# Exponentials computed twice on ScalarE in place of a cast on VectorE

**Trace summary.** The page is one execution under the profiler, slowest core; times in us unless marked ns, Lnnn a source line. Parts: engine busy times, 40 slices in busy tenths (PEclk is TensorE's granted clock), DMA queues, the critical chain, the costliest instruction groups (busy, mean ns, idle before and its releaser), DMA issues. The chain is left out here.

```text
span 1249.0 us, 18761 instructions
## 1 busy us (share of the span) xinstructions
PE 1135.2 (91%) x6232; PEld 972.9 (78%) x6232; DVE 810.0 (65%) x1081; ACT 457.1 (37%) x610; POOL 556.9 (45%) x259
## 2 busy tenths in 40 slices
PE   3999998889999999999999999998659999999996
PEld 2999997778887788788887888886447888888874
DVE  6554421677878887788778877878755555555542
ACT  5221110144534454444444454445532222222220
POOL 5111001056665555656665665566432435344331
PEclk9999998799999999999999999999788999999998
DMA  7556434544345444544454444334793433424100
GB/s 236 165 130 173 109 91 134 156 123 127 98 123 146 123 102 116 148 119 106 131 138 120 105 134 128 91 90 160 176 266 93 141 110 115 136 84 140 44 35 34
DMA packets 156929, 156.06 MB, mean 125 GB/s; under 512 B 86560, under 2 KB 142112, under 8 KB 154832
## 3 DMA queue, kind: packets, MB, share of 16 engines
q1 hardware_dynamic: 152816, 140.75, 41.7%
q0 software_dynamic: 4064, 14.68, 3.5%
HBM read 99.03 MB, written 37.39 MB: 109 GB/s over the span
## 5 line engine op out<-in xcount | busy, mean ns | idle before, releaser
L720 DVE TENSOR_REDUCE a_row_max<-a_ps 112x2 f32<-112x750 f32 x248 | 232.2, 936 | 118.9 <-PE a_ps L584 117.4
L824 POOL TENSOR_TENSOR p_buf<-a_p_f,p_buf 125x1344 fp32r<-125x1344 f32 x60 | 184.9, 3081 | 183.8 <-DVE p_buf L743 183.8
L836 ACT ACTIVATE a_p_f<-b_ps 125x1344 f32<-125x1344 f32 x128 | 165.6, 1294 | 204.7 <-PE b_ps L597 201.0
L824 POOL TENSOR_TENSOR a_p_lo<-a_p_f,p_buf 125x1344 fp32r<-125x1344 f32 x60 | 184.9, 3082 | 96.8 <-DVE p_buf L743 96.8
L584 PE MATMUL a_ps<-a_k_st,a_q_st 96*112 96x376 f32 x496 | 134.0, 352 | 40.6 <-DVE a_row_max L720 39.6
L611 PE MATMUL o_ps<-p_buf,a_v_st 125*66 125x448 f32 x384 | 142.3, 370 | 4.5 <-POOL p_buf L820 2.6
L584 PEld LDWEIGHTS a_ps<-a_k_st,a_q_st 96*112 96x112 f32 x496 | 79.4, 178 | 64.5 <-DVE a_row_max L720 57.6
L743 DVE CAST p_buf<-a_p_f 125x1344 fp32r<-125x1344 f32 x128 | 114.7, 896 | 10.4 <-PE o_ps L612 10.0
L1068 PE MATMUL o_w_ps<-o_wo_hi,o_a_hi 128*128 128x512 f32 x224 | 92.4, 412 | 14.5 <-DVE o_a_lo L1357 8.0
L597 PE MATMUL b_ps<-a_q_st,a_k_st 98*125 98x448 f32 x384 | 104.1, 380 | 0.2 <-ACT a_p_f L836 0.2
L1140 PE MATMUL o_f_ps<-o_sign,o_xs_hi 128*128 128x512 f32 x224 | 93.2, 416 | 3.2 <-DVE o_xs_lo L1293 3.2
(11 more groups left out here) (165 smaller groups left out, 2711.3 us busy)
## 6 DMA issues: line engine op xcount, KB each, us to landing
spare<-in_ctx_t SPq DMA_DIRECT2D x16, 1504.0 KB, 6.8
a_q_st<-q_scratch SPq DMA_DIRECT2D x96, 224.0 KB, 3.7
o_scratch<-a_o_sb SPq DMA_DIRECT2D x128, 115.5 KB
q_scratch<-p_buf SPq DMA_DIRECT2D x256, 56.0 KB, 1.7
a_k_st<-a_k_hi SPq DMA_DIRECT2D x256, 47.0 KB, 2.3
spare<-o_scratch SPq DMA_DIRECT2D x84, 128.0 KB, 3.3
q_x_in<-in_x POOLq DMA_DIRECT2D x16, 448.0 KB, 4.4
spare<-r_scratch SPq DMA_DIRECT2D x56, 128.0 KB, 3.5
```

Source lines behind the costliest of these rows:

```text
L720: dve.tensor_reduce(row_max[:, g // 4, (g % 4) * 4 + 2 * p:(g % 4) * 4 + 2 * p + 2], row_banks(s, p)[0:Q, 0:2, 0:K], AX, ALU.max).then_inc ...
L824: pool.tensor_tensor(p_lo[g % 2][:], p_f[g % 2][:], f(p_hi[g % 2][:]), ALU.subtract).then_inc(p_lo_ready, 1)
L836: act.activation(p_f[g % 2][:], b_ps[0:KCS, :, 0:REP * Q], ACT.Exp, scale=SCALE).then_inc(exp_ready, 1)
```

**Old kernel.**

| | before |
|---|---|
| median time | 1251.87 us |
| span of the profiled execution | 1249.0 us |
| TensorE matmuls busy | 1135.2 us (91%) |
| VectorE busy | 810.0 us (65%) |
| ScalarE busy | 457.1 us (37%) |
| GpSimd busy | 556.9 us (45%) |
| the same over 480 to 530 us of the span: TensorE / VectorE / ScalarE / GpSimd | 47.35 / 39.13 / 23.25 / 30.86 us of 50 |

**Reference program.**

```python
x = x + xattn(layernorm(x), ctx_4096, ...)
x = x + ffn(layernorm(x), ...)
# xattn:
scores = einsum('bhqd,bhkd->bhqk', q, k) / sqrt(HEAD_DIM)
attn = softmax(scores, axis=-1)
out = einsum('bhqk,bhkd->bhqd', attn, v)
```

**Patch.** For every group, ScalarE runs the exponential over `b_ps` twice: first into `p_hi` with the output rounded to fp32r, then into `p_f` in float32. VectorE no longer copies `p_f` to `p_hi`. The wait for the P·V that last read that `p_hi` buffer moves from VectorE to ScalarE. GpSimd's subtraction `p_lo = p_f - p_hi` waits for both passes. In the last batch VectorE still does two thirds of the subtraction.

```diff
 # VectorE
-                def split_p(s, b, g):
+                def split_p_last(b, g):
+                    dve.wait_ge(p_hi_ready, NG * b + g + 1)
                     dve.wait_ge(exp_ready, NG * b + g + 1)
-                    if s is None or s > 0 or g >= 2:
-                        dve.wait_ge(pv_mm, NG * b + g - 1)
-                    dve.tensor_copy(p_hi[g % 2][:], p_f[g % 2][:]).then_inc(p_hi_ready, 1)
-                    if s == B - 1:
...
+                    dve.wait_ge(pv_mm, NG * b + g - 1)
...
-                        if on(s, 0):
-                            split_p(s, n, g)
+                        if s == B - 1:
+                            split_p_last(n, g)
 # GpSimd
                             pool.wait_ge(p_hi_ready, NG * n + g + 1)
+                            pool.wait_ge(exp_ready, NG * n + g + 1)
                             pool.tensor_tensor(p_lo[g % 2][:], p_f[g % 2][:], f(p_hi[g % 2][:]), ALU.subtract).then_inc(p_lo_ready, 1)
 # ScalarE
                 def exponentials(s, b, g):
                     act.wait_ge(b_mm, NG * b + g + 1)
+                    if s is None or s > 0 or g >= 2:
+                        act.wait_ge(pv_mm, NG * b + g - 1)
+                    act.activation(p_hi[g % 2][:], b_ps[0:KCS, :, 0:REP * Q], ACT.Exp, scale=SCALE).then_inc(p_hi_ready, 1)
                     if s is None or s > 0 or g >= 2:
                         act.wait_ge(p_lo_ready, NG * b + g - 1)
...
                     act.activation(p_f[g % 2][:], b_ps[0:KCS, :, 0:REP * Q], ACT.Exp, scale=SCALE).then_inc(exp_ready, 1)
```

More of the change, by code:

```diff
@@ L737, in take_turned @@
                     dve.tensor_copy(max_t[h][:], bank[0:32, 0:Q]).then_inc(t_ready, 1)
-                def split_p(s, b, g):
+                def split_p_last(b, g):
+                    dve.wait_ge(p_hi_ready, NG * b + g + 1)
                     dve.wait_ge(exp_ready, NG * b + g + 1)
-                    if s is None or s > 0 or g >= 2:
-                        dve.wait_ge(pv_mm, NG * b + g - 1)
-                    dve.tensor_copy(p_hi[g % 2][:], p_f[g % 2][:]).then_inc(p_hi_ready, 1)
-                    if s == B - 1:
[L745 to L749, removed]
+                    dve.wait_ge(pv_mm, NG * b + g - 1)
+                    if g == 0:
+                        dve.wait_ge(p_lo_ready, NG * b)
+                    dve.tensor_tensor(p_lo[g % 2][:, 0:2, :], p_f[g % 2][:, 0:2, :], f(p_hi[g % 2][:, 0:2, :]),
+                                      ALU.subtract).then_inc(p_lo_ready, 1)
                 def split_v(s, n, par, job):
```

**Estimate beforehand.** TensorE was taken to set the pace in attention. Loop (+2.3 us a batch), negation (up to +1.3) and earlier context subtraction (about 0.6 off) netted +1.7 to +3.0 over 15 batches, +25 to +45 us: 1285 us, range 1262 to 1308.

**Outcome.** Run time went up by 5.8%.

The changed kernel took 1323.42 us (median of 4 runs, 1321.92 to 1324.95) beside 1251.95 us for the kernel before: a ratio of 1.0578, 95% interval 1.0557 to 1.0598, or 71.5 us more. That is the forecast direction, and 15 us above the top of the forecast range.

What follows compares the result with a forecast made beforehand.

Steps and rivals of the forecast that it cites:

- The loop of 5.0 us through both passes: ScalarE and TensorE in attention: column scores to end of P·V, two passes and hand-over, 5.0 us; some +2.3 us a batch.
- VectorE's context subtraction would end earlier: VectorE in attention: GpSimd starts later, so the 2.00 us gap behind this subtraction should lose about 0.6 us.
- The held negation, up to 1.3 us a batch: VectorE in attention: the negation meets the start of GpSimd's pass, may be held almost 3 us: up to +1.3 us a batch.
- Fifteen like batches at +1.7 to +3.0 us: Whole attention phase: net +1.7 to +3.0 us a batch over 15 batches, so +25 to +45 us.

**Why the prediction was right in its direction and too small in its size.**

**The main cause.** The change makes the first of two passes wait for P·V, so that column scores, P·V and two passes of 1.29 us (the second starts 1.19 us behind the first) follow one another in a loop of 5.06 us, where six of the eight groups of a full batch had taken 4.1 to 4.9 us, and most groups of the last batch 2.8 us. With the same two passes in the other order, so that only the second waits for P·V, the kernel took 1232.9 us, 90.5 us less than the changed kernel's 1323.4 and 1.5% less than the kernel before. A second pass on ScalarE is therefore not what cost the time, but a wait for P·V that stands ahead of both passes. The 90.5 us hold what the loop brought with it: VectorE's negation of the row maxima, 2703 ns on average in the changed kernel and 1658 in the reordered one, and the clock of the last batch, 0.63 and 1.00 of full speed.

**The loop of 5.0 us through both passes: right, its price a little small.** Groups 5 and 6 came out at 5.08 and 5.07 us on average over the 13 full batches. The prediction had five of eight groups stretch by 0.15 to 0.6 us, 2.3 us a batch. Its rows cover groups 2 to 5 of one batch; groups 0 and 1, at 4.11 and 4.24 us, are below 5 us too. With the held negation out of the way six groups stretched by 0.20 to 0.95 us, 2.9 us a batch.

**VectorE's context subtraction would end earlier: right, and a little better.** The prediction gave group 2 back 0.6 us. It fell from 7.99 to 6.93 us, and TensorE's gap behind the subtraction from 2.00 to 1.04 us. Group 7 gave back another 0.5 us, which was not foreseen. One reading was rough: in the kernel before, the subtraction of 2.87 us did not end just as GpSimd's pass did. It ended at 510.25 us, and the pass at 509.44:

```profile
506.35 3.09 POOL L824 TENSOR_TENSOR a_p_lo<-a_p_f,p_buf 125x1344 fp32r<-125x1344 f32 x1 [1.65 <-DVE p_buf L743]
```

The subtraction takes 0.93 us where nothing holds it, so it was held to the end of the pass and then did most of its own work.

**The held negation, up to 1.3 us a batch: right in mechanism, and larger.** The prediction said that VectorE's tiny negation would meet the start of GpSimd's pass and not its end. Its mean went from 1539 to 2703 ns. With a single-input form that took 0.17 us (and without the 0.18 us instruction behind it, which makes the low part) the kernel took 1300.8 us, 22.6 us less. A batch has two negations, and the periods of their groups fell from 6.06 to 5.05 and from 5.85 to 5.06 us, together 1.8 us a batch.

**Fifteen like batches at +1.7 to +3.0 us: the step that failed.** The prediction priced 15 of the 16 batches alike and had no term of their own for the last two. The thirteen full batches lost 3.16 us each, just above the top of its term, 41 us in all and within the 25 to 45 us forecast. The last two lost 10.7 and 19.9 us. The loop hardly shrinks with TensorE's work: batch 14 has no key projection left to do, and batch 15 has only column scores and P·V. Its last four periods were 2.83 to 2.85 us before; all seven were 5.3 to 6.3 us after. The price of a loop is its length less the period that was there, and that period was read from full batches alone. With the last batch alone put back to one exponential and a cast, the kernel took 1296.7 us, 26.7 us less than the changed kernel: that batch took 19.4 us from its first to its last exponential instead of 41.7, and the batch ahead of it 37.9 instead of 43.7.

**A slower clock, not foreseen.** In the last batch the mean granted clock was 0.63, between its levels of 1.2 and 2.4 GHz and nearer the lower, where the kernel before had 0.92; the batch ahead of it had 0.88 against 1.00. TensorE had been idle 2.5 to 2.9 us before each group's column scores. Most of its P·V matmuls came 0.37 us apart instead of 0.20. From the rows at full clock, such a group would take about 2.1 us to the end of P·V, 2.5 for the passes and 0.15 of hand-overs, so 4.75 us, against a mean of 5.95: an estimate of 8 of batch 15's 20 us. With the wait for P·V alone put into the kernel before, where the clock of that batch was 1.00, a group took 3.53 us, and a second pass 1.19 us behind the first would make it 4.72. In the kernel with the passes the other way round TensorE was idle 1.4 to 1.5 us before the column scores, and the clock in that batch was 1.00. The Trainium skill, "TensorE: Matmul & The Clock Gate", section "The HAM clock gate", says that the clock is set by how busy the engine has been recently. The traces agree as far as they go: the same instructions had 0.63 with the longer gaps and 1.00 with the shorter ones.

**Where the 71.5 us are.** The runs take away 26.7 us with the last batch and 22.6 with the negation. If the two add up, which was not run together, some 22 us are left. By the periods 13 full batches at 2.9 us for the loop, less 1.0 for group 2 and 0.5 for group 7, make 18 us of them; the rest is not traced.

**The wait on its own.** Put alone into the kernel before, the wait cost 56 us (1308.0 us), through a loop over VectorE's cast and row maxima that the change itself removes with the cast. The wait and the second pass are no two prices that add up.

**What to carry to other kernels.**

When a wait is moved to another engine, follow what stands behind it in that engine's queue until the chain comes back to its start: the sum is a lower bound for the period, and its price is counted separately in every stage, dearest where the other engines have least to do. Of several passes over one tile, put those that need no buffer from the consumer ahead of the wait. And test a repair for the loop that it closes itself: of the six trials here, one traded a 5 us loop for another of 5 us, and one removed a loop and lost more to a held instruction.

**What the runs showed of the hardware.**

A VectorE instruction on 112 rows of 16 numbers takes 0.16 to 0.18 us, but 3.0 us where GpSimd's subtraction of 1344 numbers a row has just begun. It was held as tensor_scalar (one SBUF input, 3.00 us) and as scalar_tensor_tensor (two, 3.07 us), and not as tensor_reduce (0.17 us, started 0.11 us after GpSimd's pass). What it waits for is the end of the pass, however much of it is left: in batches 1 to 13 of the kernel before, all 26 negations started 1.3 to 1.8 us into a pass and ended 0.02 to 0.04 us behind it, and after the change all 26 started 0.02 to 0.12 us into one and ended the same 0.02 to 0.04 us behind it. The row maxima, which read PSUM, took 0.93 or 0.94 us in all 94 cases that lay wholly inside a pass of the changed kernel. The Trainium skill, "GPSIMD Engine Reference", key points, says that GpSimd shares its SBUF interfaces with VectorE and that contention arises "with DVE instructions in a 2-port perf mode or with two SBUF inputs". The held scalar_tensor_tensor and the context subtraction, of two SBUF inputs each, agree with this. The held tensor_scalar agrees if it ran in such a mode, which no run here shows. The tensor_reduce, of one input, and the row maxima were spared, which agrees too.
